# Causal masks of an attention stage moved from VectorE to GpSimd's select

**Profiler page.** The page is one execution under the profiler, slowest core; times in us unless marked ns, Lnnn a source line. Parts: engine busy times, 40 slices in busy tenths (PEclk is TensorE's granted clock), DMA queues, the critical chain, the costliest instruction groups (busy, mean ns, idle before and its releaser), DMA issues. The chain is left out here.

```text
span 1450.7 us, 32990 instructions
## 1 busy us (share of the span) xinstructions
PE 1167.0 (80%) x11380; PEld 740.1 (51%) x11380; DVE 1117.8 (77%) x2557; ACT 804.8 (55%) x1477; POOL 658.4 (45%) x859
## 2 busy tenths in 40 slices
PE   7679963798988989898848995458987988898894
PEld 6369952455545545554627994343433544443333
DVE  6959973888888897899786996567868877876644
ACT  3768844445235325311347884127876677778781
POOL 2366633763674674356347663453333431521100
PEclk6779985698988889999658997558998999999996
DMA  8035340000000000000502332000000000000000
GB/s 284 13 91 174 90 61 21 22 9 2 23 9 2 20 12 1 2 2 1 173 26 75 91 89 51 15 15 10 7 23 5 17 26 1 16 8 9 1 16 8
DMA packets 55714, 55.09 MB, mean 38 GB/s; under 512 B 9882, under 2 KB 44484, under 8 KB 55556
## 3 DMA queue, kind: packets, MB, share of 16 engines
q1 hardware_dynamic: 46468, 34.37, 7.5%
q0 software_dynamic: 9088, 18.63, 6.0%
HBM read 32.26 MB, written 20.71 MB: 37 GB/s over the span
## 5 line engine op out<-in xcount | busy, mean ns | idle before, releaser
L2143 ACT ACTIVATE l_probs<-l_ps 128x1024 f32<-128x1024 f32 (+1 forms) x320 | 288.0, 946 | 100.1 <-PE l_ps L2029 98.2
L781 POOL DMA_INDIRECT ffn_yg<-y_rows,ffn_index x156 | 156.1, 1001 | 82.5 <-PE ffn_ps_t L796 39.6
L2048 PE MATMUL l_ps<-l_probs,l_vs 128*32 128x512 f32 (+3 forms) x1536 | 165.1, 519 | 27.3 <-DVE l_oTs L2376 15.8
L864 ACT ACTIVATE ffn_hT<-ffn_ps_h,experts_b1T,experts_scales 128x256 f32<-128x256 f32 x312 | 151.1, 563 | 30.6 <-PE ffn_ps_h L811 29.8
L263 POOL DMA_INDIRECT combine_og<-o_rows,combine_place x128 | 139.3, 1088 | 54.0 <-issue 31.5
L1307 PE MATMUL ssm_ps<-ssm_X,ssm_near 32*32 32x256 f32 x2048 | 138.2, 421 | 1.9 <-DVE ssm_Y L1750 1.9
L2367 DVE TENSOR_TENSOR l_probs<-l_probs,last_tri 128x256 f32<-128x256 f32 x256 | 101.8, 435 | 41.4 <-ACT l_probs L2143 39.9
L2029 PE MATMUL l_ps<-l_qkT 32*128 32x512 f16 (+3 forms) x768 | 109.7, 338 | 18.1 <-ACT l_probs L2143 16.0
L889 DVE SCALAR_TENSOR_TENSOR ffn_h<-ffn_hT,experts_scales,ffn_h 128x512 f16<-128x512 f32 x156 | 117.2, 751 | 5.5
L827 PE MATMUL ffn_ps_o<-experts_w,ffn_h 128*128 x624 | 113.0, 220 | 2.1 <-DVE ffn_h L889 2.0
L1549 POOL TENSOR_TENSOR ssm_u_out<-ssm_ysum,ssm_zx 128x256 f32<-128x256 f32 x32 | 69.0, 2157 | 99.4 <-DVE ssm_ysum L1761 99.3
(11 more groups left out here) (354 smaller groups left out, 2965.9 us busy)
## 6 DMA issues: line engine op xcount, KB each, us to landing
o_rows<-ffn_out_sb SPq DMA_DIRECT2D x78, 128.0 KB, 1.9
y_rows<-ffn_y SPq DMA_DIRECT2D x8, 512.0 KB, 4.9
kept_w<-experts_w SPq DMA_DIRECT2D x16, 256.0 KB
experts_w<-kept_w SPq DMA_DIRECT2D x16, 256.0 KB, 5.6
ffn_yg<-y_rows,ffn_index POOLq DMA_INDIRECT x156
x_res<-in_L_attn_x SPq DMA_DIRECT2D x4, 512.0 KB, 6.2
prep_raw<-in_L_ffn_W SPq DMA_DIRECT2D x1, 2048.0 KB, 10.7
prep_raw<-in_L_ffn_W SPq DMA_DIRECT2D x8, 256.0 KB, 5.5
```

The lines of the kernel that those rows point to most:

```text
L781: g_.indirect_dma_start(yg[:, i % RING, j].rearrange("p n d -> p (n d)"), None, w.y_rows.ap(), bass.IndirectOffsetOnAxis(ap=index[:, n:n + ...
L864: s.activation(hT[:, i % 2, c, :], ps_h[:, i % 2, c, :], ACT.Gelu, bias=w.b1T[:, bass.ds(e * HC + c, 1)], scale=SC[:, 6:7]).then_inc(h_rea ...
L2048: ins = t_.matmul(ps_o[VP * h:VP * h + VP, q0 % H:q0 % H + width], vs[:, s % 2, kb, h, :], probs[:, n % PSLOTS, i, at:at + width], start=( ...
L2143: s_.activation(probs[:, w % PSLOTS, i:i + n, 0:width], ps_s[w % 2][:, i:i + n, 0:width], ACT.Exp, scale=SCALE / (UNIT * UNIT)).then_inc(S ...
```

**Old kernel.**

| what | value |
|---|---|
| time, median of 3 | 1458.83 us |
| the profiled execution's own time | 1452.51 us |
| its span in the profile | 1450.7 us |
| busy TensorE (PE) / VectorE (DVE) / ScalarE (ACT) / POOL | 1167.0 / 1117.8 / 804.8 / 658.4 us |
| mask multiplications (L2367), whole span | 256 in 101.8 us |
| exponentials of the attention (L2143) | 320 in 288.0 us |
| the last stage's attention, roughly | 982 us to 1418 us |

**Computes.**

```python
x = L0_attn_x                                              # (4, 1024, 128)
x = x + 0.5 * _L0_ffn_ref(_layernorm(x), ...)              # 8 experts, top 2, hidden 512
x = x + _L0_attn_ref(_layernorm(x), ...)                   # state space layer
x = x + 0.5 * _L0_ffn_ref(_layernorm(x), ...)              # the same experts again
x = x + 0.5 * _L1_ffn_ref(_layernorm(x), ...)              # base matrix + 8 rank-16 experts, top 2 of 10
x = x + _L1_attn_ref(_layernorm(x), ...)
x = x + 0.5 * _L1_ffn_ref(_layernorm(x), ...)

# _L1_attn_ref: 16 heads of 8
q, k, v = _l2norm(heads(Wq, bq)), _l2norm(heads(Wk, bk)), heads(Wv, bv)
scores = jnp.clip(jnp.einsum('bhqd,bhkd->bhqk', q, k) * SCALE, -5.0, 5.0)
scores = jnp.where(causal, -10000.0, scores)               # keys after the query
attn = jax.nn.softmax(scores / 1.5, axis=-1)
out = jnp.einsum('bhqk,bhkd->bhqd', attn, v)
return (out @ Wo.T + bo) * 0.5
```

**Change tried.** The masks leave VectorE's program and go into POOL's. There each is an `affine_select` in place: an element of the diagonal block is kept where query minus key is at least 0 and is set to 0.0 elsewhere; it reads no triangle. The counts of the semaphore `m_done` and the nominal places (`BEGIN + w + 1.2`) are the same as before. In POOL's program three other things change: the two gathers of a tile, which stood together, are placed one at a time, and from group 2 on a group's gathers begin at `L1_AT[g] - 23` with steps of 2, and not at `L1_AT[g] - 9` with a tile per unit; each variance's chain of small operations is cut in two parts 1.5 units apart; and the staging of values for step s is placed at `LAST_GATHER[s - 2] + 2.4`, before `+ 0.8`. The program of `combine.fetch` keeps its meaning elsewhere.

```diff
--- before.py
+++ after.py
@@ -260,9 +260,12 @@
         if tile >= GRING:
             pool.wait_ge(self.x_added, 2 * (tile - GRING) + 2)
         for k in range(2):
-            self.core.nc.gpsimd.indirect_dma_start(self.og[:, tile % GRING, k], None, self.o_rows.ap(),
-                                                   bass.IndirectOffsetOnAxis(ap=self.place[:, k, tile:tile + 1], axis=0)
-                                                   ).then_inc(self.fetched[tile % GRING], 16)
+            self.fetch_row(tile, k)
+
+    def fetch_row(self, tile, k):
+        self.core.nc.gpsimd.indirect_dma_start(self.og[:, tile % GRING, k], None, self.o_rows.ap(),
+                                               bass.IndirectOffsetOnAxis(ap=self.place[:, k, tile:tile + 1], axis=0)
+                                               ).then_inc(self.fetched[tile % GRING], 16)
 
     def add(self, dve, tile):
         dve.wait_ge(self.fetched[tile % GRING], 32 * (tile // GRING + 1 + self.layer * TILES // GRING))
@@ -2185,6 +2188,8 @@
                     g_.tensor_scalar(mean, mean, 0.5, None, ALU.mult).then_inc(chain.sem, 1)
                     g_.tensor_scalar(half, half, 0.25, None, ALU.mult).then_inc(chain.sem, 1)
                     chain.n += 2
+                    pool.wait_ge(chain.sem, chain.n)
+                    yield 1.5
                     chain.link(g_.tensor_scalar(var, var, 1.0 / D, LN_EPS, ALU.mult, ALU.add))
                     chain.link(g_.tensor_tensor(var, var, half, ALU.add))
                     g_.tensor_tensor(core.rstd[:, ts], var, core.minus_half[:, 0:GROUP], ALU.pow).then_inc(S[f"rstd{i}"], 1)
@@ -2204,8 +2209,8 @@
                 def values():
                     for s in range(cut.steps):
                         g, hg, b = s // 4, s % 4, s // 8
-                        yield M[0] - 3 if s == 0 else (LAST_GATHER[s - 2] + 0.8 if s >= 2 else M[0] - 2.5) if s % 4 else max(
-                            LAST_GATHER[s - 2] + 0.8, uses.at(("p", g), 15.6))
+                        yield M[0] - 3 if s == 0 else (LAST_GATHER[s - 2] + 2.4 if s >= 2 else M[0] - 2.5) if s % 4 else max(
+                            LAST_GATHER[s - 2] + 2.4, uses.at(("p", g), 15.6))
                         if hg == 0:
                             pool.wait_ge(S["v_taken"], g + 1)
                         if s >= 2:
@@ -2213,14 +2218,28 @@
                         nt = GROUP * (g % 2 + 1)
                         g_.tensor_copy(vs[:, s % 2, 0:nt, :, 0:VW], V[:, b % 2, 0:nt, hg]).then_inc(S["v_staged"], 1)
 
+                def masks():
+                    for w, (s, visits) in enumerate(cut.works):
+                        yield BEGIN + w + 1.2
+                        if cut.masks[w]:
+                            pool.wait_ge(S["e_done"], cut.exps_done[w])
+                        for i, n, at, _ in cut.masks[w]:
+                            p = probs[:, w % PSLOTS, i:i + n, at:at + P]
+                            g_.affine_select(p, p, [[0, n], [1, P]], ALU.is_ge, 0.0, base=0, channel_multiplier=-1).then_inc(S["m_done"], 1)
+
                 g_.memset(vs[:], 0.0).then_inc(S["zeroed"], 1)
                 pool.wait_ge(S["zeroed"], 1)
                 def fetch(g):
                     for j in range(GROUP):
-                        yield j
-                        combine.fetch(pool, g * GROUP + j)
-
-                interleave([(0, values())] + [(L1_AT[g] - 9, fetch(g)) for g in range(GROUPS)] + [(0, uses.moving(("p", g), heads(g))) for g in range(GROUPS)] +
+                        yield 4 * j if g >= 2 else j
+                        tile = g * GROUP + j
+                        if tile >= GRING:
+                            pool.wait_ge(combine.x_added, 2 * (tile - GRING) + 2)
+                        combine.fetch_row(tile, 0)
+                        yield 4 * j + 2 if g >= 2 else j
+                        combine.fetch_row(tile, 1)
+
+                interleave([(0, masks()), (0, values())] + [(L1_AT[g] - (9 if g < 2 else 23), fetch(g)) for g in range(GROUPS)] + [(0, uses.moving(("p", g), heads(g))) for g in range(GROUPS)] +
                            [(at[g], norm(i, g)) for i, at in enumerate((L1_AT, P_AT, L2_AT)) for g in range(GROUPS)])
                 core.clear(pool)
 
@@ -2357,15 +2376,6 @@
                             ins = v.tensor_tensor(split[:, :, n, :, lo, :], qn, split[:, :, n, :, hi, :], ALU.subtract)
                     ins.then_inc(S["split_ready"], 1)
 
-                def masks():
-                    for w, (s, visits) in enumerate(cut.works):
-                        yield BEGIN + w + 1.2
-                        if cut.masks[w]:
-                            dve.wait_ge(S["e_done"], cut.exps_done[w])
-                        for i, n, at, _ in cut.masks[w]:
-                            p = probs[:, w % PSLOTS, i:i + n, at:at + P]
-                            v.tensor_tensor(p, p, tri[:].unsqueeze(1).broadcast_to([P, n, P]), ALU.mult).then_inc(S["m_done"], 1)
-
                 def close():
                     for s in range(cut.steps):
                         g, hg = s // 4, s % 4
@@ -2404,7 +2414,7 @@
                 chain.n += 3
                 v.tensor_copy(ident16[:], core.ident[:]).then_inc(S["const_ready"], 1)
                 dve.wait_ge(chain.sem, chain.n)
-                interleave([(0, masks()), (0, close())] + [(L1_AT[g] - 3, take_experts(g)) for g in range(GROUPS)] +
+                interleave([(0, close())] + [(L1_AT[g] - 3, take_experts(g)) for g in range(GROUPS)] +
                            [(0, uses.moving(("e", g), project(g))) for g in range(GROUPS)] +
                            [(0, uses.moving(("p", g), heads(g))) for g in range(GROUPS)] +
                            [(0, uses.moving((i, g), lora(i, g))) for i in range(2) for g in range(GROUPS)])
```

**After the run.** The kernel now needs 0.87% less time.

The changed kernel takes 1445.37 us (median; 1444.84 to 1446.47) beside 1459.38 us for the kernel before: 14.0 us less, a ratio of 0.9913 with a 95% interval of 0.9896 to 0.9931. That is faster by 0.9%, near the forecast of 1447 us.

A forecast was written before the change was run, and what follows sets the result against it. TensorE, busiest in the last stage, was taken as the bound, with at most 44 us idle to win. Terms of 12 and 8 us won less 8 us lost gave net about 12 us: 1447 us, 8 times in 10 between 1432 and 1466.

The forecast's parts named there:

- The limit of TensorE: Last stage, 1000 to 1400 us: TensorE, busiest at 355.99 us, has at most 44 us idle to win; exponentials keep part.
- The forecast shares: Engine loads from 1000 to 1400 us: VectorE falls from about 77% to some 55%, POOL comes to some 60%.
- the 99.4 us of multiplications: Last stage: 250 triangle multiplications of 0.435 us, taken as VectorE's work in the 400 us, leave it.
- 12 + 8 us won from VectorE's shorter queue: Last stage: 12 us from waits for masks and copied sums, 8 us from normalization, base and expert weight chains.
- The 8 us that the prediction looked for in VectorE's chains: Last stage: 8 us more won from VectorE's chains for normalization, base and expert weights.
- Half of the 23.2 us of direct waits: TensorE's waits for masks (7.4 us) and VectorE's copy of the sums (15.8 us): half, 12 us, won.
- 8 us lost to masks behind POOL's pieces and to later staged values: POOL's stream: masks queue behind a gather (1.02 us) or power (1.06 us), and values are staged later; 8 us lost.
- The select itself: POOL's mask of 128x256 elements: estimated at 0.5 us from the values' copies, so 125 us more on POOL.
- The strongest way to the other side: POOL in order: masks behind its waits, or selects of about 1 us, come late; about 1475 us; chance of slower 0.23.
- the parting as a help: POOL's stream: parting gathers and variances lets masks slip in between; no separate size given.
- 20 us won and 8 us lost: Whole sum for the last stage: 12 and 8 us won on VectorE, 8 us lost on POOL, net about 12 us.

**Why the prediction was right, and which of its terms missed.**

**The main cause.** VectorE's freed time made the kernel faster, by more than the masks lose on POOL. With the masks on POOL and 256 unneeded statistics of 416 ns on VectorE where the masks had stood, the kernel took 1472.32 us; without them, as changed, 1445.37 us. That is 27.0 us for VectorE's freedom. Set against it is the price of masks that come from POOL: with POOL's new order and the masks still on VectorE the kernel took 1456.27 us, and with the masks on POOL and VectorE loaded about as much 1472.32 us, so 16.0 us. The new order by itself gives 3.1 us (1459.38 - 1456.27; not distinguishable from none). These are three steps of one way from the kernel before to the changed one, so they must add up to the 14.0 us measured; what the runs give is their sizes.

The table has the median of each kernel, and from one trace of each the length of the last stage (from the clearing of the staged values to the end) with TensorE's busy and idle time in it. Its matrix instructions are the same 3592 in all.

| kernel | time | last stage | TensorE busy | idle |
|---|---|---|---|---|
| before (a trace of 1459.60 us) | 1459.38 | 566.5 | 444.7 | 121.7 |
| POOL's new order, masks on VectorE | 1456.27 | 563.1 | 441.7 | 121.4 |
| masks on POOL, statistics on VectorE | 1472.32 | 577.1 | 447.5 | 129.6 |
| changed | 1445.37 | 553.3 | 437.6 | 115.7 |
| gathers' new places alone, masks on VectorE | 1450.94 | 559.2 | 439.7 | 119.5 |
| masks on POOL, gathers' new places | 1453.11 | 556.6 | 437.3 | 119.2 |
| masks on POOL, old order | 1482.99 | 591.0 | 452.1 | 139.0 |

Inside the stage the three steps are 3.4 us won, 14.1 us lost and 23.8 us won, 13.2 us in all. What the differences between medians have beyond that comes from the stages ahead, which no edit touches and which end between 887.9 and 895.5 us in these traces, and from how far a traced execution lies from its median. Of the 23.8 us, 13.9 are idle time of TensorE and 10.0 are busy time: its waits for VectorE fell from 83.2 to 70.9 us, and the same instructions ran faster.

How much of the gain needs the masks' move depends on what it is compared with. The gathers' new places alone, with the masks still on VectorE, already gave 1450.94 us, 8.4 us less than the kernel before. Beside that kernel the whole change gains 5.6 us, and the intervals of the two ratios (0.9922 to 0.9982 and 0.9896 to 0.9931) overlap. With only the gathers in their new places, the masks' move changed the time by 2.2 us the other way (1453.11 us).

**The limit of TensorE.** The prediction read TensorE as the engine to win from, with 44 us of idle time at most in the 400 us from 1000 to 1400, and forecast 1447 us (1432 to 1466). The time fell within the range and near its centre. The limit itself showed nothing: TensorE is idle for 44.0 us in that window in the kernel before and in the changed one, while in the whole last stage it is idle for 121.7 and 115.7 us. The forecast shares were VectorE at 55% and POOL at 60% of that window; they came to 58% and 52%. The prediction read the 99.4 us of multiplications as those of these 400 us, but they are those from 990 to 1450 us; VectorE's busy time in the 400 us fell by 73.5 us.

**"12 + 8 us won from VectorE's shorter queue".** In the main the mechanism was right, and its size too small: 27.0 us. TensorE's waits for any result of VectorE in the last stage fell by 22.2 us (93.1 to 70.9 us, the masks' own 7.2 us among them), those for the exponentials by 6.2 us (20.1 to 13.9 us). The 8 us that the prediction looked for in VectorE's chains of normalization, base and expert weights are not in such waits: those for a normalized tile stayed (31.8 and 33.5 us), as did those for the expert weights (16.6 and 16.4 us). What fell is the wait for the copy of the sums (16.1 to 7.5 us), for the masks, for the splitting of queries and keys (9.4 to 4.3 us) and for the last sum into x (2.4 us to none).

**"Half of the 23.2 us of direct waits".** This step failed in one of its two halves. The prediction took 12 us of the gain from TensorE's waits for a mask (7.4 us) and for VectorE's copy of the sums (15.8 us). The second did fall by half, to 7.5 us, but the first tripled, to 22.7 us, and the two together rose to 30.2 us. All waits for VectorE or POOL came out even, 93.1 us before (VectorE alone) and 70.9 + 22.7 = 93.6 us after: what VectorE gave, the masks on POOL took.

**"8 us lost to masks behind POOL's pieces and to later staged values".** This term missed by half: 16.0 us (14.1 us in the last stage). TensorE waits 22.7 us for POOL's masks, in 13 places and up to 4.7 us long, where it waited 7.2 us for VectorE's; it nowhere waits for a staged value. The select itself was well estimated, 0.5 us against 449 ns in the mean and 406 ns in the median, beside 418 ns for the multiplication. By the Trainium skill, "GPSIMD Engine Reference", section 4.1 (Engine selection), POOL is about half as fast as VectorE on two inputs and roughly at line rate on one; the select, with one input, agrees. So the select's length does not explain the loss. In each of the two longest waits, 4.7 us, POOL worked almost without a break: on the first part of a variance, a gather, one mask, the second part of the variance with a power of 1.05 us, and only then on the mask that was waited for. TensorE's granted clock is 0.50 from 1120 to 1125 us, where the first of these waits ends, so its next instructions are slow as well.

**The strongest way to the other side.** The prediction named POOL's in-order stream, with each mask late behind POOL's wait for an attention product ahead of the staged values or with selects of about 1 us, at 1475 us. In the changed kernel neither came: that wait shrank from 181.6 to 33.5 us and the select takes 449 ns. With the masks moved and POOL's old order the kernel did become slow, 1482.99 us, but for another reason at the place that was followed: eight gathers of about 1 us with a variance between them held seven selects back for 13 us. TensorE waited 4.93 us there, and then worked at a granted clock of 0.50 for 8.6 us, so that eight products took 1.94 us in place of 1.07. The gathers' parting and move brings the kernel to 1453.11 us; of the 34.5 us by which the last stage shortens with it, 14.7 are busy time of TensorE, 7.0 lie ahead of the first exponential, and only 3.0 are direct waits for masks. The prediction saw the parting as a help and did not see that without it the move loses 23.6 us.

**What the sum lacked.** Two terms. First, the attention starts earlier: the first exponential comes 87.0 us into the stage and not 90.8 us, since the gathers of group 2 (954.5 to 965.0 us, in front of group 1's splitting) are mostly done at 938 to 946 us. With the divided variances and the later staging added to the gathers' new places, and the masks still on VectorE, most of what these gave was lost again (1450.94 to 1456.27 us); with the masks on POOL the same addition gained (1453.11 to 1445.37 us). Second, of the 13.2 us by which the last stage shortened (566.5 to 553.3 us), 7.2 us are not idle time of TensorE but busy time of the same 3592 instructions (444.74 to 437.55 us), and 6.0 us are idle time (121.7 to 115.7 us). In an execution of 1459.60 us the kernel before has TensorE's granted clock at 0.67 and 0.65 in the 10 us after a gap of 2.48 us at 1188 us, a wait for VectorE's mask; the changed kernel has no gap of that length there and a clock of 1.00. A sum of idle times can't contain this. The 7.2 us are a matter of the execution, too: in its shortest traced one, of 1452.51 us, the kernel before has 438.3 us of busy time, only 0.8 us more than the changed kernel. It was partly luck that the missing terms and the mis-sized ones cancelled: 27.0 us and 3.1 us won and 16.0 us lost, where the prediction had 20 us won and 8 us lost.

**What stays open.** Why one execution of the kernel before kept the clock at 1.00 after the same gap after which it fell in two others, and lasted some 6 us less in this stage, no run tells. Whether the later staging or the divided variances brings the last 7.7 us (3.3 us in the stage) was not tried, nor why the two together lose time while the masks are on VectorE.

**What to carry to other kernels.**

Work that fills an engine can cost the busiest engine time though the first engine has idle time left: VectorE was 77% busy, and taking this work off it, with the waits that went with it, was worth 27 us. When an operation that others wait for moves to an in-order engine with long pieces (gathers of 1 us here), part those pieces and place them first; the move without it cost 24 us, and with the whole new order it gained 14. Try the new order without the move as well: here the gathers' places alone gave 8.4 of the 14 us. A late result can cost the waiting engine twice, by the wait and by a lower clock behind it, so look at busy times as well as at waits. To tell the relief of one engine from the price on the other, put the old load back as work that nobody waits for.

**What the runs showed of the hardware.**

- POOL and VectorE slow each other when VectorE multiplies two tensors from SBUF while POOL selects: the selects went from 449 to 534 ns and the multiplications from 435 to 529 ns, and the kernel took 19 us more than with statistics of one tensor in their place, where the select took 430 ns and the statistics 416 ns. The Trainium skill, "GPSIMD Engine Reference", section 1 (Specifications), tells of contention between POOL and those instructions of VectorE that have two SBUF inputs; these runs agree, though the statistics also write less (6 values for each partition, not 256).
- The select in place of 128x256 elements took 396 ns at least, 406 ns in the median and 1398 ns at most in the changed kernel.
- The granted clock after one and the same gap of TensorE near 1188 us fell to 0.67 and 0.65 (windows of 5 us) in one execution and to 0.52 and 0.79 in a second, and stayed at 1.00 in a third of the same kernel. Its two levels are 1.2 and 2.4 GHz, so the windows between 0.50 and 1.00 hold both. After a gap of 4.93 us in the kernel with the masks moved and POOL's old order it was 0.50, the lower level, for 8.6 us. The Trainium skill, "TensorE: Matmul & The Clock Gate", Part 1, calls the number of slow matmuls at a kernel's start run-variable for one and the same kernel; these traces show a difference between executions too, though in the middle of the kernel.
- The kernel before ranged over 17.3 us (1451.39 to 1468.68 us in 19 runs), the changed one over 1.6 us in four.
